# The root of five layer norms, moved from VectorE and ScalarE to one power on GpSimd

## The diff under test

A constant tile of -0.5 is filled on GpSimd at the start. `moments` ends with the addition that gives variance + eps. GpSimd waits for it and raises it to the power of -0.5, at one point of its list for each norm. In the first norm this point stands after the fill of `q_blk` and ahead of the two large fills of the value buffers. ACT's five square roots and the loads of Sqrt are gone; the load of Exp behind the roots goes too, and Exp is loaded once at the start and once after the experts of the first layer.

```diff
+        minus_half = sb("minus_half", [P, B])
...
             chain.sync()
-            chain.step(dve.tensor_tensor(rvar[:], mv[:, :, 1], mv[:, :, 2], ALU.add))
-            chain.sync()
-            dve.reciprocal(rvar[:], rvar[:]).then_inc(s[var], 1)
+            dve.tensor_tensor(rvar[:], mv[:, :, 1], mv[:, :, 2], ALU.add).then_inc(s[var], 1)
+
+        def root(pool, s, var, std):
+
+            pool.wait_ge(s[var], 1)
+            pool.tensor_tensor(rstd[:], rvar[:], minus_half[:], ALU.pow).then_inc(s[std], 1)
...
             own.step(pool.memset(ones[:].bitcast(F32), 1.0))
+            own.step(pool.memset(minus_half[:], -0.5))
             pool.memset(k_st[:, :, :, 0:1].bitcast(F32), 0.0).then_inc(ready["keys"], 1)
             pool.memset(q_blk[:, 0:2].bitcast(F32), 0.0).then_inc(ready["blocks"], 1)
+            own.sync()
+            root(pool, a0, "var", "std")
             for half, v in enumerate(vals_of):
                 own.step(pool.memset(v, 0.0))
...
             pool.memset(q_blk[:, 2:4].bitcast(F32), 0.0).then_inc(ready["rezeroed"], 1)
+            root(pool, a0, "var2", "std2")
...
                 low_parts(s, e, e, 2 * F0)
+            root(pool, s, "var", "std")
...
             s = a1
+            root(pool, s, "var", "std")
...
                                    ALU.subtract).then_inc(s["wlou"], 1)
 
+            root(pool, s, "var", "std")
+
...
-            act.preload_act_table(ACT.Sqrt)
+            act.preload_act_table(ACT.Exp)
             act.wait_ge(came["qk"], 16)
...
-            act.wait_ge(s["var"], 1)
-            act.activation(rstd[:], rvar[:], ACT.Sqrt).then_inc(s["std"], 1)
-            act.preload_act_table(ACT.Exp)
             tokens_copies(0, 2)
...
-            act.preload_act_table(ACT.Sqrt)
             act.wait_ge(s["pv"], STEPS)
             copy(heads_t[1][:, G - 1, :], ps[:, 6 + (SUPER - 1) % 2, :]).then_inc(s["ot"], 1)
-            act.wait_ge(s["var2"], 1)
-            act.activation(rstd[:], rvar[:], ACT.Sqrt).then_inc(s["std2"], 1)
...
-                act.wait_ge(s["var"], 1)
-                act.activation(rstd[:], rvar[:], ACT.Sqrt).then_inc(s["std"], 1)
-                act.preload_act_table(ACT.Exp)
...
-            act.preload_act_table(ACT.Sqrt)
+            act.preload_act_table(ACT.Exp)
             acc_copy(s)
...
-            act.wait_ge(s["var"], 1)
-            act.activation(rstd[:], rvar[:], ACT.Sqrt).then_inc(s["std"], 1)
...
-                if n == 2 * G:
-                    act.preload_act_table(ACT.Exp)
                 round_piece(s, n, bank1(n))
...
-            act.preload_act_table(ACT.Sqrt)
             weighted_values(B - 1)
```

## The computation

```python
def _layernorm(x, axis=-1, eps=1e-05):
    m = jnp.mean(x, axis=axis, keepdims=True)
    v = jnp.var(x, axis=axis, keepdims=True)
    return (x - m) / jnp.sqrt(v + eps)

x = x + _L0_xattn_ref(_layernorm(x), ctx_1024, ...)   # a second norm on its heads
x = x + _L0_ffn_ref(_layernorm(x), ...)               # 16 experts, 4 chosen
x = x + _L1_xattn_ref(_layernorm(x), ctx_1024, ctx_1024, ...)
x = x + _L1_ffn_ref(_layernorm(x), ...)               # a base and 8 experts, 2 chosen
```

## Where the time went without the edit

| | |
|---|---|
| time, median of 3 | 474.27 us (472.73 to 474.99) |
| the profiled execution's span | 473.4 us |
| busy: PE, DVE, ACT, POOL | 413.7, 353.6, 241.6, 239.4 us |
| the chain that ended last, by engine | PE 50%, DVE 16%, POOL 14%, issue 11%, ACT 5% |
| ACT, load of a table (lines 455, 486, 528, 545 twice, 553 twice, 594, 625, 643) | 10 loads, 1.28 us each |
| DVE, reciprocal of the variance (line 217), 128x8 | 5 times, 203 ns |
| ACT, square root (lines 485, 532, 544, 617), 128x8 | 5 times, 208 ns |
| POOL, fill of 128x8 (line 369) | 10 times, 105 ns |
| POOL, product of 128x256 (line 426) | 16 times, 952 ns |

### Its profile

How to read it: one execution, slowest core, us unless ns; L and a number is a source line. 1 busy time by engine, 2 the same in 40 slices (tenths; PEclk the granted TensorE clock), 3 DMA queues, 4 the chain that set the end, 5 groups by cost and what they waited for, 6 DMA issues and landing times.

```text
span 473.4 us, 8059 instructions
## 1 busy us (share of the span) xinstructions
PE 413.7 (87%) x2716; PEld 297.6 (63%) x2726; DVE 353.6 (75%) x608; ACT 241.6 (51%) x412; POOL 239.4 (51%) x215
## 2 busy tenths in 40 slices
PE   0799999999876999999866899975989999999995
PEld 0567776876564566666454688864766666666763
DVE  5586766673567788888667888866857898888884
ACT  3437666456244355455436534334566755666652
POOL 9233334233211566666300799983047656676661
PEclk9989999999867899999989899996799999999997
DMA  8200000000000011111002113002001111010001
GB/s 288 81 24 24 23 24 24 24 24 3 0 24 0 17 33 50 33 39 34 7 0 66 45 36 106 4 1 62 17 1 49 47 47 47 5 43 17 0 2 44
DMA packets 15328, 16.72 MB, mean 35 GB/s; under 512 B 2113, under 2 KB 12353, under 8 KB 15298
## 3 DMA queue, kind: packets, MB, share of 16 engines
q1 hardware_dynamic: 15298, 16.33, 11.7%
HBM read 11.86 MB, written 0.52 MB: 26 GB/s over the span
## 4 chain that ended last, share of the span: by engine, by line
PE 50%; DVE 16%; POOL 14%; issue 11%; ACT 5%; DMA 1%; POOLq 1%; DVEq 0%; another core or an unknown queue 0%; ACTq 0%
PE ps L1077 48%; POOL room L390 4%; POOL room L414 4%; DVE q_blk L1030 4%; POOL room L417 3%; POOL room L426 3%; DVE room L1024 2%; PE ps L1088 2%; DVE xn L703 1%; ACT room L453 1%; ACT rnd L453 1%; DMA resid<-x_dram 1%; ACT room L651 1%; DVE neg_max L784 1%; DVE stats L839 1%
## 5 line engine op out<-in xcount | busy, mean ns | idle before, releaser
L390 POOL TENSOR_TENSOR room<-room 128x512 f32<-128x512 f32 (+1 forms) x80 | 113.7, 1422 | 86.4 <-ACT room L584 49.0
L1077 PE MATMUL ps<-x_hi,exp_hi 128*128 128x512 f32 (+1 forms) x172 | 85.8, 499 | 4.2 <-DVE room L1024 3.0
L1077 PE MATMUL ps<-x_lo,exp_hi 128*128 128x512 f32 (+1 forms) x172 | 69.7, 405 | 0.0
L1077 PE MATMUL ps<-x_hi,exp_lo 128*128 128x512 f32 (+1 forms) x172 | 69.2, 402 | 0.0
L1030 DVE TENSOR_TENSOR q_blk<-room,q_blk 128x512 fp32r<-128x512 f32 (+1 forms) x54 | 66.4, 1230 | 3.2 <-ACT q_blk L453 3.1
L376 POOL TENSOR_TENSOR shift<-cst,neg_max 128x512 fp32r<-128x512 f32 x32 | 33.3, 1041 | 66.4 <-DVE neg_max L784 66.4
L453 ACT ACTIVATE room<-ps 128x512 f32<-128x512 f32 x56 | 33.2, 594 | 40.6 <-PE ps L1077 38.7
L1077 PE MATMUL ps<-q_blk 128*128 128x512 f32 (+1 forms) x162 | 48.5, 409 | 4.8 <-DVE q_blk L1030 4.4
L508 ACT ACTIVATE room<-ps 128x512 f32<-128x512 f32 x64 | 34.9, 596 | 34.2 <-PE ps L1077 34.0
L453 ACT ACTIVATE q_blk<-room 128x512 fp32r<-128x512 f32 (+1 forms) x54 | 34.0, 630 | 34.4 <-DVE room L1024 34.1
L1024 DVE TENSOR_TENSOR room<-room,ps 128x512 f32<-128x512 f32 (+1 forms) x54 | 36.5, 676 | 15.7 <-POOL room L390 14.6
(11 more groups left out here) (167 smaller groups left out, 804.9 us busy)
## 6 DMA issues: line engine op xcount, KB each, us to landing
exp_f<-experts_dram SPq DMA_DIRECT2D x9, 352.0 KB, 3.0
q_blk<-q_st SPq DMA_DIRECT2D x48, 64.0 KB, 2.0
exp_f<-experts_dram SPq DMA_DIRECT2D x16, 128.0 KB, 2.1
exp_d<-experts_dram SPq DMA_DIRECT2D x9, 192.0 KB, 2.9
room<-qk_w_dram SPq DMA_DIRECT2D x2, 512.0 KB, 6.4
exp_d<-experts_dram SPq DMA_DIRECT2D x16, 64.0 KB, 1.8
q_blk<-q_st SPq DMA_DIRECT2D x4, 192.0 KB, 3.4
resid<-x_dram SPq DMA_DIRECT2D x1, 512.0 KB, 4.2
```

Source lines behind the costliest of these rows:

```text
L390: pool.tensor_tensor(unit, unit, wbc[0:unit.shape[0], at, :], ALU.mult).then_inc(s["glw"], 1)
L1077: return pe.matmul(dst, lhs, rhs, start=start, stop=stop, skip_group_check=True)
```

## Timing with the edit

The edit cost 2.2% of the run time.

The changed kernel takes 484.63 us (median of 4, 484.46 to 486.18), against 474.63 us (median of 4) for the kernel before: a ratio of 1.0218 (95% interval 1.0183 to 1.0253), 10 us slower. One execution further down, 479.62 us with the power in two halves, fell into a slower state of the chip and is left out of that run's median. The profiled executions span 482.7 and 473.4 us.

What follows compares the result with a forecast made beforehand. The kernel was taken to be bound by chains of engines waiting for one another, each norm a link. Terms +0.7 - 0.5 - 1.1 - 1.0 = -1.9 us took 474.27 to 472.4 us, between 469.6 and 476.5.

Steps and rivals of the forecast that it cites:

- links of a chain which nothing covers: At each norm, engines wait in turn through moments, root, normalising pass and transposes, so the link's length counts; four lie bare.
- The price of the power: Root of each norm: one power on GpSimd estimated at 0.6 us, 0.7 us with the hand-over.
- The term: Four bare norms: each loses about 0.15 to 0.2 us through the power on GpSimd, 0.7 us in all.
- The first norm: Normalising passes at the start: the covering GpSimd fill ends earlier, so they end about 1 us sooner.
- The two table loads on the path: Loads at the last heads copy and the second attention's keys: removing them returns 0.5 and 1.1 us.
- the second gain: Rounding of the second attention's keys: removing the table load ends VectorE's 1.16 us wait, counted as 1.1 us.
- The way to the other side: Power takes 2 us, four bare norms lose 1.55 us each, first-norm gain vanishes: 478.9 us; slower by over 0.5%: 0.16.

## Review

### Why the prediction was wrong

The forecast was 472.4 us, between 469.6 and 476.5, and a slight gain as the likeliest; the kernel takes 484.63 us, 10 us more than before. The main cause is the power itself: 1.64 us for 128x8 on GpSimd, where reciprocal and square root took 0.20 and 0.21 us. It lengthens four bare norm links by 1.24 us each, 4.97 us in all, and costs the start 1.5 us. The start loses 1.9 us more, because two large GpSimd fills now lie beside its four normalising passes instead of one. With a product of the same shape in place of the power, which leaves the normalisation out in its value, the kernel took 474.66 us beside 476.11 for the kernel before, and the 1.9 us were still lost.

- That the norms are links of a chain which nothing covers was right: what the root's link grew by was seen again at the passes behind it (the kernel lagged 2.03 us ahead of the second norm's root and 3.27 us behind it).
- The price of the power was the step that failed first: estimated at 0.6 us, between a fill and a product on GpSimd, it measured 1.64 us. The term was put at 0.7 us for four norms and came to 5.0. The rows bounded simple operations, and the power belongs to neither. The product of 128x8 measured 0.206 us, so not even GpSimd's small tiles are slow; the operation is. The Trainium skill, GPSIMD Engine Reference, section "Elementwise — side-by-side cycle accounting", gives about 2.6 cycles per element to an addition of two inputs; the product, short at 0.206 us for eight columns, is in keeping with that, while the power's 0.16 us per column (from 1.64 us for eight columns and 1.01 us for four) is of another order.
- The first norm was forecast to end 1 us sooner, because the fill that covers its passes would start at 8.1 and end at 11.6 us; its passes ended 3.4 us later. Here the overlap was wrong and the sign of the term turned: a second fill of 3.5 us starts 0.8 us behind the first, only three of the four passes got through between them, and the forecast had no term for the fourth. With the product in place of the power, the first fill ran from 7.68 to 11.19 us, close to what was forecast, and the last pass still ended 1.9 us later than before. The slow power, after which the first fill began only at 9.21 us, added the other 1.5 us. Held back until the passes were through, the same fills cost them nothing: the passes took 1.11 us instead of 7.83, and the kernel 479.9 us. The mechanism, a fill on GpSimd that holds up VectorE's passes, was read rightly from the kernel before. The Trainium skill, SBUF — State Buffer, section "SBUF: two separate sides", says that the two engines share a pair of ports, that of a GpSimd operation and a VectorE operation in a mode of two ports whichever starts first has it for its whole instruction, and that an operation of two inputs collides only with a GpSimd operation that reads SBUF. For the fills the traces agree: passes of one tile waited out a fill (up to 4.09 us), a subtraction of two tiles ran through one in its usual 0.69 us, and with the order turned a fill took 3.65 instead of 3.51 us. They agree for the subtraction too: a GpSimd copy that began beside one took 1.23 us in the kernel before, and 0.28 us away from it. For the power they differ, and the measurement decides: with the power in two halves, in the fourth norm the second half began first, and passes and power then ran side by side at their usual times (2.14 us for eight passes, 1.99 us for both halves).
- The two table loads on the path gave what was forecast: TensorE's wait of 0.53 us for the last heads copy and VectorE's wait of 1.16 us for the keys are gone. But the second gain does not show at the end of its stage, since the projections of that stage ran at a granted clock of 0.81 instead of 0.90 and kept TensorE busy 12.44 us instead of 11.20.
- The forecast had no term for the clock. In the second attention TensorE was busy 2.9 us longer for the same matmuls. With the product in place of the power the two stretches stood at 0.89 and 0.95 again, near the 0.90 and 0.95 before; with the power kept and the fills held back, or the power in two halves, they stood at 0.82 and 0.92. TensorE's wait ahead of them was 2.1 to 2.3 us where the clock was the higher one and 2.9 to 3.5 us where it was the lower. That the longer waits at the norms lower the clock fits this, but the wait was not changed by itself on unchanged data, and so this cause stays open.
- The way to the other side that was named, a power of 2 us and 478.9 us, had the right cause and too small a sum: it let the fills cost no more than before and the clock stay, and its 1.55 us for each norm came to 1.24.

With both costs taken away, fills held back and a product for the power, the kernel took 468.84 us, 1.7% below the kernel before, with the normalisation left out in its value. But 3.7 us of this were won at the start, by passes that no fill lies beside; the kernel before was not run with its fills held back and might win them too.

### What to carry to other kernels

Price an operation that no row shows by a wide range, whatever its shape: on GpSimd 128x8 took 0.206 us for a product and 1.64 us for a power. When a wait is put into an engine's list, look at all that stands behind it and when that will now start: fills that had run ahead of a stage can land on it, here a second one behind the first. If a slow operation must stay on a bare link, cut it so that the consumer can begin on the first part: two halves shortened each link by 0.64 us, 2.6 us in all. That kernel took 472.85 us, 1.0% less than the one before by the ratio, but it owes more to the start, which came 7.0 us earlier than with the power in one piece, because the passes ran ahead of the fills.

### What the runs showed of the hardware

A large fill on GpSimd (128x4096, 3.5 us) stops VectorE's one-tile passes for its whole length: two of them stretched four passes from 1.11 to 7.83 us. A pass that ran when a fill began made the fill 0.14 us longer (3.65 us). Which of them started first moved the end of the first norm by 7 us: 17.1 us where the first of two fills led by 0.09 us, 10.1 where the passes led by 0.9. A power on GpSimd and such passes do not stop each other: in one norm two powers of four columns took 1.99 us and eight passes 2.14 us side by side. A subtraction of two tiles on VectorE ran through a fill in its usual 0.69 us, but a GpSimd copy that began beside one took 1.23 us instead of 0.28. A power on GpSimd costs about 0.38 us and 0.16 us per column, estimated from 1.64 us for eight columns and 1.01 us for four; a product of eight columns took 0.206 us.
